# Two-way expert choice by one product, biases added beforehand, and dummy products ahead of the routed tiles

**Trace summary.** One profiled execution on the slowest core, in us unless ns is written; L12 is line 12 of the kernel. 1 busy time (PEld: TensorE's weight loads), 2 busy tenths in 40 slices (PEclk: granted clock), 3 DMA queues, 4 the chain that ended last, 5 costly groups with the idle time before them and its releaser, 6 DMA issues.

```text
span 680.3 us, 10898 instructions
## 1 busy us (share of the span) xinstructions
PE 640.9 (94%) x3818; PEld 525.2 (77%) x3818; DVE 317.3 (47%) x966; ACT 287.8 (42%) x630; POOL 243.2 (36%) x261
## 2 busy tenths in 40 slices
PE   7968889898969999999999999999999999999996
PEld 5956667676825666788888888889898988899895
DVE  5989988775301111182212221212121222388998
ACT  6478878875312222274233333323323333622340
POOL 7137764521400000155484444443444402331220
PEclk9999999999979999999999999999999999999999
DMA  7350000005921111125201101010100005000001
GB/s 261 145 179 2 2 1 2 1 1 211 368 102 31 47 47 45 33 63 186 63 12 51 39 23 39 23 39 23 39 23 0 0 1 165 6 1 1 1 17 46
DMA packets 25049, 39.80 MB, mean 59 GB/s; under 512 B 3184, under 2 KB 17712, under 8 KB 24880
## 3 DMA queue, kind: packets, MB, share of 16 engines
q1 hardware_dynamic: 24240, 37.17, 16.3%
q0 software_dynamic: 768, 2.10, 1.0%
HBM read 33.23 MB, written 6.03 MB: 58 GB/s over the span
## 4 chain that ended last, share of the span: by engine, by line
PE 65%; DVE 20%; ACT 6%; issue 4%; POOL 3%; DMA 2%; SPq 0%; DVEq 0%; POOLq 0%; ACTq 0%
PE banks L1437 10%; PE banks L1439 9%; PE banks L1438 9%; PE banks L1667 8%; PE banks L1788 4%; PE banks L1777 4%; PE banks L1683 4%; PE banks L1877 2%; PE banks L1789 2%; PE banks L1778 2%; DVE work L751 2%; DVE stats L716 2%; DVE top L748 2%; PE banks L1535 2%; DVE junk L1073 2%
## 5 line engine op out<-in xcount | busy, mean ns | idle before, releaser
L987 DVE TENSOR_TENSOR masked<-banks,decay 128x512 f32<-128x512 f32 x32 | 22.1, 692 | 144.1 <-PE banks L1778 144.1
L654 POOL TENSOR_TENSOR square_sum<-square_sum,squares 128x512 f32<-128x512 f32 x32 | 41.1, 1285 | 127.4 <-ACT squares L1352 127.4
L1437 PE MATMUL banks<-xh,wh 128*128 128x512 f32 (+1 forms) x200 | 80.2, 401 | 0.2 <-DVE xl L735 0.2
L1439 PE MATMUL banks<-xh,wl 128*128 128x512 f32 (+1 forms) x200 | 77.1, 386 | 0.0
L1438 PE MATMUL banks<-xl,wh 128*128 128x512 f32 (+1 forms) x200 | 77.1, 385 | 0.0
L1667 PE MATMUL banks<-gu,xgT 128*128 x120 | 56.8, 618 | 1.8 <-ACT xgT L1281 1.8
L996 DVE SCALAR_TENSOR_TENSOR heads<-gd,banks 128x512 f32 (+1 forms) x32 | 22.0, 688 | 62.7 <-PE banks L1789 62.7
L584 POOL TENSOR_TENSOR qm<-qT,headmask 128x256 f32<-128x256 f32 x64 | 38.6, 617 | 35.5 <-PE banks L1528 33.2
L1352 ACT ACTIVATE squares<-banks 128x512 f32<-128x512 f32 x32 | 19.1, 598 | 64.5 <-DVE heads L996 64.5
L1535 PE MATMUL banks<-ident,pr 128*128 128x128 f32 x192 | 32.4, 278 | 13.1 <-ACT prT L1252 12.3
L1439 PEld LDWEIGHTS banks<-xh,wl 128*128 128x128 f32 x200 | 37.6, 188 | 8.5
(11 more groups left out here) (285 smaller groups left out, 1781.4 us busy)
## 6 DMA issues: line engine op xcount, KB each, us to landing
gu<-in_gu SPq DMA_DIRECT2D x8, 1024.0 KB, 9.3
head_raw<-in_heads SPq DMA_DIRECT2D x16, 384.0 KB, 3.1
dn<-in_dn SPq DMA_DIRECT2D x8, 512.0 KB, 10.6
v_raw<-in_vpairs SPq DMA_DIRECT2D x8, 256.0 KB, 2.6
wo<-in_wo SPq DMA_DIRECT2D x1, 2048.0 KB, 8.2
sorted_in<-zero_row SPq DMA_DIRECT2D x15, 128.0 KB, 4.0
xg<-sorted_in SPq DMA_DIRECT2D x15, 128.0 KB, 2.2
sorted_out<-yb SPq DMA_DIRECT2D x15, 128.0 KB, 1.7
```

The lines of the kernel that those rows point to most:

```text
L654: pool.tensor_tensor(square_sum[:, half], square_sum[:, half], squares[:, half], ALU.add)\
L987: dve.tensor_tensor(masked[:, p, :, 0:S], banks[:, 4:6, 0:S], decay[:, ds(h, 1), :].broadcast_to([P, TB, S]), ALU.mult)
L1437: pe.matmul(dst, lh, rh, start=first, stop=False)
L1439: return pe.matmul(dst, ll, rh, start=False, stop=last)
```

**Old kernel.**

| what | value |
|---|---|
| median of 3 runs (lowest to highest) | 683.09 us (682.29 to 683.22) |
| the profiled execution, its own time and its span | 682.04 us, span 680.3 us |
| TensorE busy, share of the span | 640.9 us, 94% |
| VectorE busy | 317.3 us, 47% |
| ScalarE, GpSimd busy | 287.8 us, 243.2 us |
| granted TensorE clock, mean of the span | 0.995 of full speed |
| chain of waits, by engine | PE 65%, DVE 20%, ACT 6%, issue 4% |
| TensorE waiting for the rows of the first routed tile | 3.9 us, once |
| TensorE waiting for the low part of the gelu (fl) | 3.4 us, 3 times, longest 2.4 us |
| last bias addition in `combine` (y, L1063) | starts at 676.43 us, takes 0.68 us |
| last operation of VectorE (x, L1065) | starts at 677.67 us, takes 0.48 us |

**Computes.**

```python
def _L0_ffn_ref(...):                    # routed part only
    logits = x @ router_w.T
    top_vals, top_idx = top_k(logits, 1)
    xr = x[None] * sigmoid(scores).T[:, :, None]
    gate, up = split(einsum('eth,ehf->etf', xr, gate_up_proj), 2)
    routed = einsum('etf,efh->eth', up * silu(gate), down_proj).sum(axis=0)
...
def _L1_ffn_ref(x, Wg, W0a, b0a, W0b, b0b, W1a, b1a, W1b, b1b):
    top_expert = argmax(softmax(einsum('bsh,eh->bse', x, Wg)))
    out0 = gelu(x @ W0a.T + b0a) @ W0b.T + b0b
    out1 = relu(x @ W1a.T + b1a) @ W1b.T + b1b
    mask0 = (top_expert == 0)
    return out0 * mask0 + out1 * (1 - mask0)
```

**Modification.** The gate's two rows are subtracted once, and one product with the difference for each tile replaces two; the choice is then a comparison with zero. The biases of both experts are added to x, each times its choice, in operations of their own (`add_biases`). ScalarE weighs the first expert's products by the choice (`weigh`), and `combine` adds these and then the second expert's products from PSUM. For the last batch element the first expert's products go into other banks, and their end is announced on its own. `choose(2)` and `choose(3)` move ahead of `relu_hidden(2)`. Ahead of the first routed tile TensorE makes 16 dummy products of 128 columns.

```diff
+        def down_bank(b, e, t):
+            return t if b == B - 1 and e == 0 else 2 + 4 * (b % 2) + t
...
+        WAIT_FILL = 16
...
+            def add_biases(b):
+                for e in range(2):
+                    for t in range(TB):
+                        xt, pick = x[:, TB * b + t, :], choice[:, TB * b + t, :]
+                        last = dve.scalar_tensor_tensor(xt, fbrow[:, e, :], pick[:, e:e + 1], xt, ALU.mult, ALU.add)
+                    l45(last)
+
             def combine(b):
+                xb = x[:, TB * b:TB * b + TB, :]
+                dve.wait_ge(weighed, b + 1)
+                l45(dve.tensor_tensor(xb, xb, weighted[:, b % 2], ALU.add))
                 for t in range(TB):
-                    dve.wait_ge(f_ready, 2 * b + t + 1)
-                    bank, xt, pick = ps[2 + 4 * (b % 2) + t], x[:, TB * b + t, :], choice[:, TB * b + t, :]
-                    f_link(dve.tensor_tensor(y[:, t], bank.rearrange("p (i e) -> p i e", i=2), fbrow[:], ALU.add))
-                    f_link(dve.scalar_tensor_tensor(xt, y[:, t, 0, :], pick[:, 0:1], xt, ALU.mult, ALU.add))
-                    dve.scalar_tensor_tensor(xt, y[:, t, 1, :], pick[:, 1:2], xt, ALU.mult, ALU.add).then_inc(x_final, 1)
+                    xt, pick = x[:, TB * b + t, :], choice[:, TB * b + t, :]
+                    if b == B - 1:
+                        dve.wait_ge(f_ready, 2 * B + t)
+                    dve.scalar_tensor_tensor(xt, ps[down_bank(b, 1, t)][:, E:2 * E], pick[:, 1:2], xt, ALU.mult, ALU.add)\
+                        .then_inc(x_final, 1)
 
             def choose(b):
                 dve.wait_ge(xn_ready, TB * (3 * B + b + 1))
                 dve.wait_ge(fg_in, 16)
+                if b == 0:
+                    ch(dve.tensor_tensor(fgrow[:, 0, :], fgrow[:, 0, :], fgrow[:, 1, :], ALU.subtract))
                 for t in range(TB * b, TB * b + TB):
-                    for e in range(2):
-                        last = dve.tensor_tensor_reduce(junk[:], xn[:, t, :], fgrow[:, e, :], 1.0, 0.0, ALU.mult, ALU.add,
-                                                        lg2[:, t, e:e + 1])
-                        ch(last)
+                    ch(dve.tensor_tensor_reduce(junk[:], xn[:, t, :], fgrow[:, 0, :], 1.0, 0.0, ALU.mult, ALU.add,
+                                                lg2[:, t, 0:1]))
                 tb = slice(TB * b, TB * b + TB)
-                ch(dve.tensor_tensor(choice[:, tb, 0:1], lg2[:, tb, 0:1], lg2[:, tb, 1:2], ALU.is_ge))
+                ch(dve.tensor_scalar(choice[:, tb, 0:1], lg2[:, tb, 0:1], 0.0, None, ALU.is_ge))
...
             choose(1)
+            choose(2)
+            choose(3)
             relu_hidden(2)
-            choose(2)
+            add_biases(0)
             combine(0)
             gelu_low(2)
-            choose(3)
+            add_biases(1)
             combine(1)
             relu_hidden(3)
             gelu_low(3)
+            add_biases(2)
+            add_biases(3)
             combine(2)
             combine(3)
...
+            def weigh(b):
+                act.wait_ge(f_ready, 2 * b + (2 if b < B - 1 else 1))
+                act.wait_ge(choice_step, 1 + (TB + 2) * (b + 1))
+                wait_past(act, x_final, TB * (b - 1))
+                for t in range(TB):
+                    last = act.activation(weighted[:, b % 2, t, :], ps[down_bank(b, 0, t)][:, 0:E], ACT.Copy,
+                                          scale=choice[:, TB * b + t, 0:1])
+                last.then_inc(weighed, 1)
...
                     relu_high(n - 2)
+                if n >= 3:
+                    weigh(n - 3)
                 if 0 <= b < B:
                     act.wait_ge(up_ready, 2 * b + 1)
...
+            weigh(B - 1)
...
             pe.wait_ge(sh_ready, FB + BEFORE)
             pe.wait_ge(tile_ready, 1)
             pe.wait_ge(gu_in, 16 * NEXP)
             pe.wait_ge(dn_in, 16 * NEXP)
+            pe.wait_ge(slot_ready, 1)
+            for i in range(WAIT_FILL):
+                pe.matmul(ps[0][:, 0:P], ones[:], ident[:], start=True, stop=True)
             turn_rows(0)
...
-                            last = product3(ps[2 + 4 * (b % 2) + t][:, i * E:(i + 1) * E], fh[:, b % 2, i, m, tc],
+                            last = product3(ps[down_bank(b, i, t)][:, i * E:(i + 1) * E], fh[:, b % 2, i, m, tc],
...
-                        if i == 1:
+                        if i == 1 or (b == B - 1 and t == TB - 1):
                             last.then_inc(f_ready, 1)
```

More of the change, by code:

```diff
@@ L245, in decoder @@
         f0, f1 = hidden[:, :, 0], hidden[:, :, 1]
-        y = sb("y", [P, TB, 2, E])
+        weighted = sb("weighted", [P, 2, TB, E])
         assert cursor[0] <= at_c + K * 8 * D1 * 4
@@ L330, in decoder @@
             sem(n) for n in ("fh_ready", "late_low", "fl1_ready"))
-        up_ready, f0_out, f1_out, f_ready, f_step, choice_step, x_final = (
-            sem(n) for n in ("up_ready", "f0_out", "f1_out", "f_ready", "f_step", "choice_step", "x_final"))
+        up_ready, f0_out, f1_out, f_ready, weighed, choice_step, x_final = (
+            sem(n) for n in ("up_ready", "f0_out", "f1_out", "f_ready", "weighed", "choice_step", "x_final"))
         out_done = sem("out_done")
@@ L1089, in gelu_low @@
                         .then_inc(fl1_ready, 1)
-            f_link, ch = Chain(dve, f_step), Chain(dve, choice_step)
+            ch = Chain(dve, choice_step)
             def weights_low(q):
@@ L1946, in down_experts @@
                         for m in range(FB):
-                            last = product3(ps[2 + 4 * (b % 2) + t][:, i * E:(i + 1) * E], fh[:, b % 2, i, m, tc],
-                                            fl[:, b % 2, i, m, tc], fbh[:, i, m, :], fbl[i][:, m, :], m == 0, m == FB - 1)
-                        if i == 1:
+                            last = product3(ps[down_bank(b, i, t)][:, i * E:(i + 1) * E], fh[:, b % 2, i, m, tc],
+                                            fl[:, b % 2, i, m, tc], fbh[:, i, m, :], fbl[i][:, m, :],
+                                            m == 0, m == FB - 1)
+                        if i == 1 or (b == B - 1 and t == TB - 1):
                             last.then_inc(f_ready, 1)
```

**Predicted.** The prediction took VectorE to bound the end and TensorE's idle time and half clock to delay the tiles' start: 683.1 - 1.6 (dummies) - 2.3 (less VectorE work) = 679.2 us, between 677.3 and 681.2.

**Effect.** New time over old: 0.9933, so faster.

| kernel | median | ratio to the kernel before, 95% interval |
|---|---|---|
| before, beside the changed one | 683.07 us (20 runs) | 1 |
| changed | 677.41 us (20 runs) | 0.9933 [0.9915, 0.9951] |

The change makes the kernel 5.7 us faster by the medians. The forecast was 679.2 us, between 677.3 and 681.2. The profiled execution of the changed kernel took 676.71 us with a span of 675.0 us (before: 682.04 and 680.3).

A forecast was written before the change was run, and what follows sets the result against it.

The forecast's parts named there:

- VectorE bounds the last stage: At the end, the chain of waits runs over VectorE's operations; net some 2.3 us less of them before the last store.
- The products taken out: In the choice on VectorE, eight products of about 0.46 us go, saving 3.7 us; one subtraction of 0.35 us comes.
- The weighed sum: On VectorE in the last stage, bias additions and weighing operations were to cost 14.6 us afterwards against 13.6 us.
- The dummies: Ahead of the first routed tile, 16 dummy products on TensorE were to gain 1.6 us at the first gate and up products.
- they hold the clock: At the tiles' start, first gate and up products run at full clock, ending near 197.9 us instead of 199.5 us.
- TensorE is busy from there on, so it should last: After the first gate and up products, TensorE has no idle time, so the 1.6 us gained there should remain.
- The 1 us of delay in the sum: Behind the dummies, the first gate and up products start near 194.2 us, about 1 us later than before.
- The feared standstill beside GpSimd: The added VectorE operations stand still for 2 us beside GpSimd's operations.
- the prediction's strongest way to a slower kernel: Clock falls despite the dummies, which delay tiles by 1 us; VectorE stands still 2 us: about 683.8 us; slower, chance 0.04.

**Why the prediction held, and where it did not.**

**The main cause.** The kernel became faster because VectorE, which sets the time of the last stage, has less to do in the choice: one product per tile in place of two. The last stage is counted here from the third batch element's first residual addition to the end of VectorE's last operation. In each of the five traces with the choice by one product it takes 56.45 to 56.51 us, in each of the three with two products 59.68 to 59.71 us, whatever else was changed: 3.2 us. With the two products alone put back into the changed kernel, the kernel took 681.92 us where the one before took 682.78; so the new order of the choices gives nothing by itself. One product in the old order was not run. With the new choice, its order and the dummies, but the weighed sum as before, it took 678.37 us against 682.78 (ratio 0.9931), as good as the full change (0.9933).

**That VectorE bounds the last stage** was right. TensorE waited 3.4 us for the low part of the gelu before and 0.2 us after, and 3.1 us again once the two products were back.

**The products taken out, forecast at 3.7 us less a subtraction of 0.35 us,** came out as forecast: 3.35 us against the 3.2 us of the last stage.

**The weighed sum, forecast to cost 1.0 us more (14.6 us against 13.6), is the step that was mis-sized.** It cost nothing: the full change's last stage is 0.06 us shorter than that of the kernel with the old sum and all else of the last stage but the weighing as changed. The prediction took 0.5 us for each of the 24 operations of 256 columns. That is the pace of operations each of which the next waits on through a semaphore (0.52 us from start to start); without such a wait the next starts after 0.40 us, and in the new form one of every two bias additions has none behind it, nor have the additions from PSUM. The changed kernel's chain shows it: from one pair of bias additions to the next it is 0.91 us (666.88 to 667.79 us), not 1.0, and from one pair of additions from PSUM to the next operation 0.79 us (670.35 to 671.14 us). By such distances the new form is about 13.4 us and the old one about 13.1 us; the 0.3 us left between them are about what VectorE lost in the old form by waiting for TensorE's last products (its next operation started 0.24 us later than that pace). The Trainium skill, "VectorE: DVE Perf Modes", section "The DRAIN you can't avoid", states that a semaphore after each operation costs nothing extra. For setting one the trace agrees: a weighed addition that counts up `x_final` has the next operation 0.40 us behind it (672.63 to 673.03 us), as has a bias addition that sets none (668.71 to 669.11 us). Where the next operation waited on the semaphore, it cost 0.12 us for each operation of 256 columns, and the measurement decides.

**The dummies, forecast at 1.6 us.** That they hold the clock was right: the clock stayed at 1.00 through the tiles' start in all six traces that have them, the first gate and up products took 3.70 us where they had taken 6.26, and with 16 dummies the second ones came 1.61 us sooner than in the profile of before. That they would be worth that much time was not shown. First, the loss without them varies: in a trace of the changed kernel with the dummies taken out, the clock was low for a shorter time and the first products took 5.10 us, so that 0.36 us were left to gain. Secondly, "TensorE is busy from there on, so it should last" did not hold in every execution: with the dummies alone in the kernel before, 0.61 us went lost between the later tiles, and with the dummies and the new choice but the old sum 1.0 us. In the latter kernel's trace the waits name a part of it:

```profile
269.97 1.02 SPq L460 DMA_DIRECT2D xg<-sorted_in  x1
...
272.73 0.44 PE L1657 MATMUL banks<-ident,xg 128*128 128x128 f32 x2 [0.18 <-DMA xg<-sorted_in]
```

TensorE turns the rows of a tile as early as 2.4 us after they are asked for (229.65 and 232.06 us for one tile of the profile of before). From 200 us on they landed after 2.1 us in the median and 2.3 us at most in that profile, after 2.3 us and 2.7 us at most in this one, and the rows above took the 2.7 us: so a slow landing stops TensorE. Three of the six traces with dummies show such a loss (0.35 to 1.0 us) and neither of the two without; whether the dummies bring it or chance does is not shown. Timed alone in the kernel before the dummies made no difference that can be measured: 682.98 against 682.78 us, ratio 0.9996 [0.9984, 1.0007], which leaves them 1.1 us at most. The changed kernel without them took 678.60 us (beside 682.78 for the kernel before), with them 677.94 (beside 682.39) on the same chip; the intervals of the ratios overlap. What they are worth there on average stays open. The 1 us of delay in the sum was there: the first gate and up products started 0.95 us later than before. Not all of it was needed: with 8 dummies the second products started 0.62 us sooner than with 16, and the clock held all the same. The median was 677.02 us against 677.94, with intervals that overlap.

**Where the rest came from.** The two profiles differ by 5.3 us: 3.2 us in the last stage, 1.6 us at the tiles' start, 0.56 us between. The last of these is chance: in the changed kernel's first profile each turn of TensorE's loop over the heads was 0.11 us shorter (32.97 against 33.08 us); a second trace of the same program showed 33.07 us. So between these two profiles more was gained than the 3.9 us forecast, because the weighed sum cost nothing (3.2 us in place of 2.3) and by that chance, while the dummies' term came in whole, as it did not against the other trace without them. The medians differ from one measurement to the next: 5.7 us below the kernel before at first, 4.5 us when measured again, and 4.2 us without the dummies. Of the last, 3.2 us are the last stage; what makes up the other 1.0 us in the medians is not shown. That the time lay within the stated range, 0.1 us above its lower end, is therefore in part luck.

**The feared standstill beside GpSimd,** with 2 us a part of the prediction's strongest way to a slower kernel (VectorE's added operations standing still while GpSimd works), is there, but it was there before. The same four bias additions in the changed kernel's timeline, once beside GpSimd's operation and once not:

```profile
652.08 3.94 DVE L1068 SCALAR_TENSOR_TENSOR x<-fbrow,choice,x 128x256 f32<-128x256 f32 x4
...
658.70 1.79 DVE L1068 SCALAR_TENSOR_TENSOR x<-fbrow,choice,x 128x256 f32<-128x256 f32 x4
```

GpSimd's subtraction ran from 653.34 us for 2.40 us, and the additions took 2.15 us longer. Before, a product of the choice stood still in their place (2.54 us where 0.43 is usual). The Trainium skill, "SBUF — State Buffer", section "Who interferes with whom", states that a VectorE instruction with two SBUF inputs contends with a GpSimd instruction that reads SBUF, and that the port pair they share is an exclusive lock; the trace agrees, 2.15 us lost beside an operation of 2.40 us.

**What to carry to other kernels.**

Before moving work between engines, find the one whose operations follow each other without a gap up to the end, and count those: taking eight products of 0.43 us from it, for one subtraction, gave 3.2 us, moving a weighed sum to another engine gave nothing, since the operations that had to be added filled the place. Price an operation by the distance of starts in its own surroundings, with a semaphore wait behind it or without, and not by its duration. Dummies that hold the clock should end when the data lands; what they hold is worth only what the clock would have lost in that execution, and transfers behind them that land late can take it back.

**What the runs showed of the hardware that had not been expected.**

The same instructions, up to the last shared product before the tiles, took from 187.73 to 190.39 us in the eight traces. The profiles place most of it in short stretches of half clock, the lower level of 1.2 GHz, that come in some executions and not in others. Windows from 124 us, before and with 8 dummies (which come later and cannot bear on it; the same instructions run some 1.7 us later there):

```profile
124.00:128.00 4.00, 2.45 (x27) 1.66 (x19) 3.90 (x20) 2.28 (x10) 3.73 (x7) 1.00 0.00 0
128.00:132.00 4.00, 3.58 (x33) 2.34 (x33) 3.15 (x16) 4.00 (x16) 0.61 (x1) 1.00 0.01 2
132.00:136.00 4.00, 3.43 (x26) 2.60 (x22) 2.88 (x14) 4.00 (x15) 1.28 (x1) 1.00 0.00 0
```

```profile
128.00:132.00 4.00, 2.11 (x13) 1.58 (x13) 3.19 (x20) 3.50 (x15) 2.23 (x5) 0.94 0.01 2
132.00:136.00 4.00, 4.00 (x30) 2.63 (x30) 2.39 (x11) 4.00 (x14) 0.00 (x0) 0.63 0.00 0
```

In the second TensorE was busy for 2.11 of the 4 us in which the clock began to fall. The profile of before has a stretch much like it, 2.45 of the 4 us from 124 us, and there the clock stayed at 1.00. Of a change of 1 us, two single traces of this kernel say little; the lengths of the last stage, cut at the same instructions, agreed to 0.06 us between kernels with the same choice.

The transfers of the first rows, asked for just before the dummies start, landed after 2.5 and 2.6 us at most in the two traces without dummies and after 3.1 to 3.5 us in the six with them. What brings this is not shown. It is why TensorE still waited 0.89 us with 8 dummies.
